# Graph layer with expert feed-forward: the additions that join a placed piece's parts, on another engine

### What does this kernel compute?

```python
def gnn(x, src, dst, w, weight, diag, bias):
    e1 = segment_sum(w[:, None] * x[dst], src, num_segments=12500)
    e4 = x - e1 * (diag + 1.0)
    return e4 @ weight + bias

x = x + gnn(layernorm(x), src, dst, edge_weight, ...)
# 8 experts, 256 -> 1024 -> 256, top 1, capacity 1.25
x = x + ffn(layernorm(x))
```

### What does the change do?

`join_parts` moves from DVE's program to POOL's, where it is called ahead of a piece's two appends. Its operations, operands and semaphores are the same.

```diff
@@ POOL
+            def join_parts(q):
+                pool.wait_ge(ev_made, q + 1)
+                if q >= 2:
+                    pool.wait_ge(app, 16 * 2 * (q - 1))
+                p3 = ev6[0:NT, q % 2, :, :, :].rearrange("p g (t v) s -> p g t v s", v=2)
+                pool.tensor_tensor(p3[:, :, 0, :, :], p3[:, :, 0, :, :], p3[:, :, 1, :, :], ALU.add).then_inc(parts_sum, 1)
+                pool.wait_ge(parts_sum, q + 1)
+                pool.tensor_tensor(ev[0:NT, q % 2, :, :, :].rearrange("p g s v -> p g v s"), p3[:, :, 0, :, :], p3[:, :, 2, :, :], ALU.add).then_inc(joined, 1)
+
...
             for q in range(NPC):
+                join_parts(q)
                 for g in range(2):
                     append(q, g)
                 if q < NG:
                     ln_scale(q)
@@ DVE
-            def join_parts(q):
-                dve.wait_ge(ev_made, q + 1)
-                if q >= 2:
-                    dve.wait_ge(app, 16 * 2 * (q - 1))
-                p3 = ev6[0:NT, q % 2, :, :, :].rearrange("p g (t v) s -> p g t v s", v=2)
-                dve.tensor_tensor(p3[:, :, 0, :, :], p3[:, :, 0, :, :], p3[:, :, 1, :, :], ALU.add).then_inc(parts_sum, 1)
-                dve.wait_ge(parts_sum, q + 1)
-                dve.tensor_tensor(ev[0:NT, q % 2, :, :, :].rearrange("p g s v -> p g v s"), p3[:, :, 0, :, :], p3[:, :, 2, :, :], ALU.add).then_inc(joined, 1)
-
...
                 if q >= 1:
-                    join_parts(q - 1)
                     append_at(q - 1)
...
-            join_parts(NPC - 1)
             append_at(NPC - 1)
```

### What did one profiled run look like?

One profiled execution on the slowest core, in us unless ns is written; L12 is line 12 of the kernel. 1 busy time (PEld: TensorE's weight loads), 2 busy tenths in 40 slices (PEclk: granted clock), 3 DMA queues, 4 the chain that ended last, 5 costly groups with the idle time before them and its releaser, 6 DMA issues. The chain is left out here.

```text
span 4031.9 us, 41902 instructions
## 1 busy us (share of the span) xinstructions
PE 2863.7 (71%) x13057; PEld 2034.1 (50%) x13057; DVE 2142.2 (53%) x5766; ACT 592.0 (15%) x1345; POOL 2225.0 (55%) x2266
## 2 busy tenths in 40 slices
PE   3445666646766767766676676666767669999998
PEld 2334555533443444434344443444434459999997
DVE  7999999962333233232333323333233257777776
ACT  2222111110101011010110101111011013222222
POOL 1322111127777777777777777777777723333333
PEclk8777887877777877688777777877877779999999
DMA  3225100014444444444444444444444433333321
GB/s 94 95 95 183 51 6 6 6 41 120 120 122 123 121 120 123 119 124 120 119 123 120 121 121 120 123 121 120 120 121 145 115 93 101 98 101 99 114 79 41
DMA packets 230344, 413.83 MB, mean 103 GB/s; under 512 B 47864, under 2 KB 151892, under 8 KB 229908
## 3 DMA queue, kind: packets, MB, share of 16 engines
q0 software_dynamic: 105760, 270.63, 23.7%
q1 hardware_dynamic: 124374, 140.54, 10.8%
HBM read 313.01 MB, written 107.58 MB: 104 GB/s over the span
## 5 line engine op out<-in xcount | busy, mean ns | idle before, releaser
L597 POOL DMA_INDIRECT big<-xs_tab,big x1764 | 1681.6, 953 | 561.0 <-issue 286.4
L941 PE MATMUL ps<-big 128*128 128x256 f32 x3528 | 1453.5, 522 | 723.1 <-DMA big<-xs_tab,big 635.4
L941 PEld LDWEIGHTS ps<-big 128*128 128x128 f32 x3528 | 721.2, 244 | 1319.2 <-issue 969.5
L885 PE MATMUL ps<-big 128*128 128x288 bf16 x1664 | 321.2, 370 | 330.8 <-DVE big L1172 330.8
L1279 DVE TENSOR_SCALAR big<-iota_f,big 128x128 f32<-128x128 f32 x1764 | 481.2, 360 | 10.3 <-PE ps L941 8.8
L550 POOL DMA_INDIRECT tab<-big,idx_app x104 | 106.4, 1023 | 673.9 <-DVE idx_app L1187 466.8
L885 PEld LDWEIGHTS ps<-big 128*128 128x128 bf16 x1664 | 244.2, 154 | 401.4 <-issue 337.3
L1286 DVE TENSOR_TENSOR big<-ps,big 128x256 f32<-128x256 f32 x98 | 41.6, 424 | 716.4 <-PE ps L941 716.4
L1172 DVE TENSOR_TENSOR big<-big 128x768 bf16<-128x768 bf16 x624 | 300.9, 560 | 1.8
L1036 PE MATMUL ps<-w_hi,hid_hi 128*128 128x256 f32 (+1 forms) x1024 | 290.6, 284 | 0.1
L1036 PE MATMUL ps<-w_hi,hid_lo 128*128 128x256 f32 (+1 forms) x1024 | 288.0, 281 | 0.0
(11 more groups left out here) (183 smaller groups left out, 3608.1 us busy)
## 6 DMA issues: line engine op xcount, KB each, us to landing
big<-xs_tab,big POOLq DMA_INDIRECT x1764, 2.8
buf_dram<-big SPq DMA_DIRECT2D x69, 258.0 KB, 3.3
big<-buf_dram SPq DMA_DIRECT2D x33, 516.0 KB
big<-in_L_ffn_w_dram SPq DMA_DIRECT2D x16, 1024.0 KB, 6.2
xs_tab<-big SPq DMA_DIRECT2D x14, 896.0 KB, 4.1
x_dram<-big SPq DMA_DIRECT2D x98, 128.0 KB, 2.0
big<-in_x_dram SPq DMA_DIRECT2D x97, 128.0 KB, 2.9
out_dram<-big SPq DMA_DIRECT2D x97, 128.0 KB, 3.0
```

The lines of the kernel that those rows point to most:

```text
L597: pool.indirect_dma_start(out=rows[:, i % RR, :], out_offset=None, in_=xs_tab[:, :], in_offset=bass.IndirectOffsetOnAxis(ap=l_idx[:, c, t: ...
L885: mm = pe.matmul(placed, oh_b[:, q % 2, :, g * GW + c], pl[:, g, :, c // 2, :, c % 2], start=(c == 0), stop=(c == GW - 1))
L941: pe.matmul(bank(6 + t % 2, 0, D), pick[:, i % RS, :], rows[:, i % RR, :], start=(c == 0), stop=(c == CH - 1)).then_inc(mm_done, 1)
```

### How long did it take before?

| what | value |
|---|---|
| time, median of 3 runs | 4036.76 us (4036.13 to 4039.09) |
| the profiled execution, its own time | 4033.63 us |
| its span in the profile | 4031.9 us |
| DVE busy over the span | 2142.2 us (53%) |
| POOL busy over the span | 2225.0 us (55%) |
| PE busy over the span | 2863.7 us (71%) |
| last addition of `join_parts` | starts at 862.32 us |
| first addition of `join_parts`, 192 numbers on 98 partitions (L1181) | 352 ns each |
| second addition (L1183) | 360 ns each |
| `ln_scale`'s product on POOL (L541), 1792 numbers on 128 partitions | 3950 ns each |

### What did the forecast say?

It took DVE to bound the sort: 0.66 us saved a piece (34 us over 52) against 0.8 to 1.3 us of holds, likeliest a net loss of 0.4 us a piece, 21 us, giving 4058 us, range 4042 to 4080.

### Faster or slower?

Run time stayed within half a per cent, up by 0.34%.

| | kernel before | changed kernel |
|---|---|---|
| time, median of 7 runs each | 4036.13 us (4031.26 to 4039.09) | 4048.21 us (4045.67 to 4052.01) |
| ratio | | 1.0034, 95% interval 1.0022 to 1.0045 |
| the profiled execution, its own time | 4033.63 us | 4051.19 us |
| its span | 4031.9 us | 4049.5 us |

The change makes the kernel 12 us slower.

What follows compares the result with a forecast made beforehand.

Steps and rivals of the forecast that it cites:

- DVE bounds the sort, and what leaves it is worth 0.66 us a piece: Sort: DVE busy 98.29 of 100 us; moving the additions saves 0.66 us a piece, 34 us over 52 pieces.
- A POOL addition stops DVE's two-input operations for its own length: Sort: each POOL addition holds DVE 0.4 to 0.65 us, two of them 0.8 to 1.3 us a piece.
- The join stands behind the append before it and misses the reduction: Sort: POOL's additions start after DVE's one-input reduction has ended, amid about 8 us of two-input work.
- Nothing later hides it: After the sort: PE, lists and gather follow DVE's end, so the sort's loss stays in the total.
- The sum: Sort: net loss of 0.15 to 0.65 us a piece, 8 to 34 us; likeliest 0.4 us a piece, 21 us.
- The other side: Sort: additions fall under the reduction or DVE's gaps, most of 34 us stays saved, about 4005 us; chance of faster 0.12.

Runs made afterwards that it cites:

- The copies: Kernel before, joins left on DVE, plus two POOL copies of 192 numbers a piece on data nobody reads: 4062.22 us, ratio 1.0070.

### Why was the prediction right?

**The main cause.** Two additions of 0.6 us, moved from VectorE (DVE) to GpSimd (POOL), stop DVE while they run, because DVE is then in operations that read two inputs, and DVE sets the pace of the sort. In a late piece of the sort they hold two tiny DVE operations from 0.19 us each to 0.73 and 0.62 us, 0.97 us in all, against 0.66 us that the move took out of DVE's row. The piece grew from 13.84 to about 14.15 us, and the kernel by 12 us, from 4036.13 to 4048.21 us. Two runs isolate it. With two such additions added on POOL on data that nobody uses, and DVE's own left in place, the kernel took 4088.28 us against 4033.48, 54.8 us more. With the moved additions held back until DVE's one-input reduction, they ran in full beside it at no cost, and the kernel took 4014.42 us, 19 us less than before. With them held back a little further, until DVE's two-input products, it took 4035.26 us and the gain was gone, so it came from what DVE does then and not from the additions being later. That the second input is what makes the difference is a reading: the reduction is the only operation that these runs show running on beside an addition, and DVE's index operation, with one matrix and a column of constants, was held too.

**Point by point.**

- *DVE bounds the sort, and what leaves it is worth 0.66 us a piece.* Right. With the additions out of DVE's way a late piece took 13.26 us and less, against 13.84, and 34 late pieces 19.4 us less (0.57 us each).
- *A POOL addition stops DVE's two-input operations for its own length, 0.4 to 0.65 us each.* The length was right, 0.60 and 0.59 us in the changed kernel. The hold was right as an upper bound: 1.22 us for two of them amid a row of DVE products, 0.97 us at the chain of small dependent operations where the change in fact puts them. Each step of that chain waits for the one before it, and part of the hold may fall into that time; this reason wasn't tested. My range of 0.8 to 1.3 us a piece holds both.
- *The join stands behind the append before it and misses the reduction.* Right, with some luck: the second append ran from 811.32 to 812.28 us, the reduction had ended at 811.96, and the additions began at 812.30. But the margin was small. The rows gave 0.69 us (823.72 against 823.03) and the prediction let both move by the same amount; in fact the append came 3.61 us behind the index operation instead of 3.96 (the reduction stayed at 2.73), and 0.34 us of margin was left. Somewhat more, and the additions would have fallen partly under the reduction.
- *Nothing later hides it.* Nearly right. The sort ended 19.2 us later in the profiled runs, and the list stage after it gave 1.6 us back.
- *The sum, 0.4 us a piece or 21 us.* This is the term that was too large, by 9 us. The hold was put at about 1.05 us and measured 0.97. A late piece lost 0.31 us where nothing else interferes, and the profiled runs differ by 17.6 us, 0.34 us a piece. The medians differ by only 12.1 us; the 5 us between the two figures are in how far single executions of one kernel lie apart (4045.67 to 4052.01 us), and no row shows where. The stated range, 4042 to 4080 us, is also wider than the sum's own 8 to 34 us, and no term stands for the rest.
- *The other side, additions under the reduction and about 4005 us.* It did not happen by itself, but it was a real possibility: one wait more brought it about, with 4014.42 us. Most of the rest was lost because the long product of the layer norm on POOL, 3.95 us, then came later and held DVE for 4.17 us a piece where it had held it for 3.42.

The Trainium skill, page "SBUF — State Buffer", section "SBUF: two separate sides", says that DVE and GpSimd share one pair of ports under an exclusive lock which a DVE operation with two inputs in SBUF needs, and that the loser fully blocks. The reduction that runs on beside POOL's additions, and the 1.22 us lost to two additions of 0.6 us, agree with it. The copies, 0.35 us each where DVE's products are over and holding DVE for 0.44 us together, do not agree with "for the whole instruction", and there the measurement decides.

**What stays open.** Why the copies hold DVE for less than they last. Why POOL's addition waited 3.0 us behind a row of DVE's products in most pieces of one run, and got in between two of them in three pieces of the same run and in others. And whether the second input, or something else about the reduction, is what spares it.

### What carries over to other kernels?

Here, moving work from DVE to POOL relieved DVE only where POOL's additions ran beside DVE's one-input reduction; elsewhere DVE paid half to all of POOL's time (0.62 to 1.22 us for the pair), and POOL was slower (0.6 us for what DVE did in 0.35). Before such a move, find in the timeline what DVE does in the very stretch where POOL will run, counting what stands in front of it on POOL, and look for a row where an unchanged small DVE operation already grows beside a POOL one. If the move is made, tie POOL's start to the beginning of a long one-input operation of DVE, and check what else on POOL that pushes into a worse place.

### What did the runs show of the hardware that I had not expected?

- POOL can be starved: an addition of 0.6 us lasted 3.61 us in the record, as DVE's two-input products of 0.55 us followed each other without a dependence. An append on POOL starves in the same way: with the additions under the reduction the appends took 2.27 us on average against 1.01 us in the kernel before, many of them 4.1 us, and the kernel was faster all the same.
- The cost of one meeting depends on what DVE is doing: the same pair of additions held DVE for 0 us (under the reduction), 0.62 us (at one dependent operation and the index operation), 0.97 us (at a chain of tiny ones) and 1.22 us (among independent products).
- A POOL copy is shorter than an addition of the same size (0.35 against 0.6 us), though beside DVE's products it lasts nearly as long (0.56 us). It holds DVE for about a third as long: 0.44 us for two copies against 1.22 us for two additions.
- POOL's transfers stretch beside DVE as well. In the kernel before with two more additions on POOL, on data that nobody uses, the first append of a piece takes 2.62 us where it began together with DVE's comparison of 3136 numbers, and 0.97 us in the changed kernel, where it began before that comparison:

```profile
721.56 1.78 DVE L1168 TENSOR_TENSOR big<-big 128x3136 bf16<-128x3136 bf16 x1
721.56 2.62 POOL L563 DMA_INDIRECT tab<-big,idx_app  x1 [7.34 <-DVE idx_app L1202]
```
